# One fused kernel of two layers: low parts of w13 made inside the group norm, and projections ahead of the transposes in attention

## The chip, the cores and the metric

The kernel runs on one core of a Trainium2 chip. The metric is the device time of one execution in microseconds. The core has five engines that run their own instruction streams and wait for each other through semaphores: TensorE (PE; its weight loads are listed as PEld), VectorE (DVE), ScalarE (ACT), GpSimd (POOL) and SyncE (SP), which here only issues transfers.

## What is computed

The input is x, 4 images of 16x16 tokens with 192 channels, so 1024 tokens. The reference, cut to what matters:

```python
x = x + conv_moe(_gn(x))            # group norm; 8 experts, top 2, inner width 512, and a shared expert:
#   shared = _gelu(xf @ w1_w.T + w1_b) * (xf @ w3_w.T + w3_b) @ w2_w.T + w2_b
t = _to_tokens(x)
t = t + attention(_ln_t(t))         # 12 heads of 16 channels, 256 tokens per image:
#   att = softmax(q @ k.T * SCALE);  att = softmax(att * mask);  out = att @ v @ w_out + b_out
t = t + ffn_moe(_ln_t(t))           # 16 experts, top 2, inner width 384, and a shared expert
```

## The kernel before, in words

Everything is float32. The order of the work is written out by hand: each engine has one block of code, and its instructions run in that order.

**The head.** SyncE issues the loads in a row: x transposed (`x_t`), group means, constants, the gate, `w13` (w1 and w3 of the shared expert, 1 MB) and its biases `b13`, then the expert weights. Both of the latter two count on the semaphore `s_w13`. VectorE computes statistics per channel, TensorE turns them into group means and then group variances by small matmuls, ScalarE takes the root, and VectorE writes the normalized input `xn_t_room`, four pieces for each half of the tokens. The shared expert multiplies at full precision with three products of a high and a low part, so w13 and xn_t are each split: ScalarE copies the high part in a rounding type (`w13_stack` for the last 64 channels, `w13_high` for the first 128, `x0_high`), and VectorE subtracts it from the original to get the low part. In before the low parts of w13 are made by `w13_low_part` in two pieces (the first 128 columns and the rest), at the places "w_low" and "w_low_rest" of VectorE's list `plan`, behind x_low0 and behind the first half of the router's "best0". Unused short matmuls (`warm_up`) fill TensorE's pauses.

**Attention.** There are 48 heads over all images, taken in 24 pairs, numbered p from 0 to 23; four heads (two pairs) are a chunk, of which there are 12, three for each image. For a pair, TensorE makes the scores (two steps or more ahead), VectorE their maximum (`neg_maximum`), ScalarE the first exponential (`exp_scores`), VectorE divides and applies the mask (`attention`), TensorE transposes (`att_transpose`), and ScalarE takes the second exponential of the transposes (`exp_att`, line 848). Per chunk, TensorE then weighs the values (`weigh_values`), ScalarE copies the result (`out_copy`), TensorE gets the sums by token (`sums_by_token`), VectorE inverts them (`invert_sums`), GpSimd repeats them, TensorE transposes these (`spread_inverses`), and VectorE multiplies (`out_norm`). These stages lag the pairs by 1, 2 and 3 steps. When the three chunks of an image are ready, TensorE multiplies with the output weights (`project`, 4 steps behind), and VectorE adds that to x (`residual`). Project and spread_inverses use the same PSUM bank, so the spread of the next image waits until the residual has read it (`x_new`).

In before the project of an image stands behind the transposes of pair 9, 15 or 21, and its residual behind the attention work of the next pair. The last two pairs are written out by themselves: TensorE transposes pair 22 before the values of chunk 10 are weighed, and pair 23 before spread 9 and sums 10. The projection of the last image is cut in three parts (`project_last`), one for each chunk. `keep_busy` puts an unused 256-column matmul where TensorE would pause. Behind this come the layer norm (`ln_stats`, `ln_rows`), its transposes (`norm_transposes`, in two halves) and the second mixture of experts.

Of the kernel before, what the change touches and what calls it, by code (L numbers as in the profile page):

```python
# [21 lines left out]
ALU = mybir.AluOpType  # L22
# [7 lines left out]
P = 128  # L30
# [115 lines left out]
def build(nc, d, out):  # L146
    with ExitStack() as ctx:
# [317 lines left out]
        def image_at(p):  # L465
# [17 lines left out]
                 "expert", (2, 1), (3, 0), (3, 1), (4, 0), (4, 1), "slots", (5, 0), (5, 1), (6, 0), (6, 1), (7, 0), "first rows", (7, 1)],  # L483
                ["x_low0", "w_low", "best0", "w_low_rest", "best1", "top2", 0, "pads", "x_low1", "ended", 1, "expert", "blocks", 2, "places", 3,
                 "slots", 4, "weights", 5, "first weights", 6, "diag0", 7, "diag1"]),
# [293 lines left out]
        def _(act):  # L779

            act.wait_ge(var_ready, 1)
            nc.scalar.sqrt(grp_rstd[:], grp_rstd[:]).then_inc(std_ready, 1)
            act.wait_ge(s_w13, 32)
            nc.scalar.copy(w13_stack[0:REST], w13[0:REST, 1]).then_inc(w13_high_ready, 1)
            act.wait_ge(xn_t_ready, NCH * IMAGES // 2)
            for k in range(NCH):
                nc.scalar.copy(x0_high[:, k, 0:HALF], xn_t_room[:, k, 0:HALF]).then_inc(x0_high_ready, 1)
            nc.scalar.copy(w13_high[:], w13[:, 0]).then_inc(w13_high_ready, 1)
            act.wait_ge(xn_t_ready, NCH * IMAGES)
            for k in range(NCH):  # L790
                nc.scalar.copy(x0_high[:, k, HALF:], xn_t_room[:, k, HALF:]).then_inc(x0_high_ready, 1)

# [77 lines left out]
            for p in STEPS:  # L870
                if p + 2 < N_PAIRS:
                    exp_scores(p + 2)
                if p == N_PAIRS - 2:
                    exp_att(p)
                if chunk_at(p, VALUES) is not None:
                    out_copy(chunk_at(p, VALUES))
                if p == N_PAIRS:
                    act_std(act, 2, 0)
                if p < N_PAIRS and p != N_PAIRS - 2:
                    exp_att(p)  # L880
# [16 lines left out]
        def _(dve):  # L897
# [10 lines left out]
            for n in range(NCH * IMAGES):  # L908
                v.bn_aggr(chan_mv[:, n, :], chan_stats[:, n, :]).then_inc(chan_ready, 1)
            dve.wait_ge(gmean_ps, 1)  # L910
            go(v.tensor_copy(grp_mean[:], bank[:, 0, 0:NCH * IMAGES]))
            go(v.tensor_tensor(chan_dev[:], chan_mv[:, :, 0], grp_mean[:], ALU.subtract))
            go(v.tensor_tensor(chan_dev[:], chan_dev[:], chan_dev[:], ALU.mult))
            v.tensor_tensor(chan_dev[:], chan_dev[:], chan_mv[:, :, 1], ALU.add).then_inc(dev_ready, 1)
            dve.wait_ge(gvar_ps, 1)
            v.tensor_scalar(grp_rstd[:], bank[:, 0, 64:64 + NCH * IMAGES], 1e-5, None, ALU.add
# [3 lines left out]
            for img in range(IMAGES):  # L920
                for k in range(NCH):
# [3 lines left out]
                                    grp_rstd[:, n:n + 1], ALU.subtract, ALU.mult).then_inc(xn_t_ready, 1)  # L925

            def w13_low_part(start, end):


                dve.wait_ge(w13_high_ready, 1)  # L930
                v.tensor_tensor(w13_stack[REST:, :, start:end], w13[REST:, 1, :, start:end],
                                w13_stack[0:REST, :, start:end].bitcast(F32), ALU.subtract).then_inc(w13_low_ready, 1)
                dve.wait_ge(w13_high_ready, 2)
                v.tensor_tensor(w13_low[:, :, start:end], w13[:, 0, :, start:end],
                                w13_high[:, :, start:end].bitcast(F32), ALU.subtract).then_inc(w13_low_ready, 1)

# [289 lines left out]
            def stage(L, s):  # L1226
                if isinstance(s, int):
                    shared(L, s)
                elif s == "first weights":
                    dve.wait_ge(s_fc1, 32)  # L1230
                    dve.wait_ge(L.expert_ready, len(L.sizes))
                    copy_weights(L, 0, 0)
                    copy_weights(L, 1, 1)
                elif s == "w_low":
                    w13_low_part(0, P)
                elif s == "w_low_rest":
                    w13_low_part(P, I0)
# [98 lines left out]

            for p in range(N_PAIRS - 2):
                attention(p)
                if p == 0:
                    neg_maximum(2)  # L1340

                if p == 3:
                    neg_maximum(p + 3)
                if chunk_at(p, SUMS) is not None:
                    invert_sums(chunk_at(p, SUMS))
                if p and image_at(p - 1) is not None:

                    residual(image_at(p - 1))
                    neg_maximum(p + 3)
                if chunk_at(p, SPREAD) is not None:  # L1350
                    out_norm(chunk_at(p, SPREAD))
                if p != 3 and p + 3 < N_PAIRS and not (p and image_at(p - 1) is not None):
                    neg_maximum(p + 3)


            attention(N_PAIRS - 2)
            attention(N_PAIRS - 1)
            residual(IMAGES - 2)
            ln_stats(0)
            out_norm(N_CHUNKS - 3)  # L1360
            invert_sums(N_CHUNKS - 2)
            out_norm(N_CHUNKS - 2)
            invert_sums(N_CHUNKS - 1)
            out_norm(N_CHUNKS - 1)
            ln_rows(2, 0)
            residual(IMAGES - 1)
            ln_stats(1)
# [14 lines left out]
        def _(pe):  # L1382
# [53 lines left out]
            def shared(L, s, g):  # L1436
# [7 lines left out]
                if L.l == 0:  # L1444
# [4 lines left out]
                    if half == 0:  # L1449
                        pe.wait_ge(w13_low_ready, 4 if ic else 2)  # L1450
                    if ic == 0 and g == 0:
# [389 lines left out]
            def chunk_stages(p):  # L1841
# [6 lines left out]
                for lag, stage_of in stages if p < N_PAIRS else (stages[1], stages[0], stages[2]):  # L1848
                    if chunk_at(p, lag) is not None:
                        stage_of(chunk_at(p, lag))  # L1850

            def keep_busy(n, free=4):
# [6 lines left out]
            for p in range(N_PAIRS):  # L1859
                if p + 3 < N_PAIRS:  # L1860
                    scores(p + 3)
                if p >= N_PAIRS - 2:

                    pe.wait_ge(p2_ready, p)
                    att_transpose(p)
                    if p == N_PAIRS - 2:
                        weigh_values(chunk_at(p, VALUES))
                    else:
                        spread_inverses(chunk_at(p - 1, SPREAD))
                        sums_by_token(chunk_at(p, SUMS))  # L1870
                    continue
# [3 lines left out]
                att_transpose(p)  # L1875
                if image_at(p) is not None:

                    project(image_at(p))

            chunk_stages(N_PAIRS)  # L1880
            chunk_stages(N_PAIRS + 1)
            project_last((0,))
            chunk_stages(N_PAIRS + 2)
            project_last((1,))
            project_last((2,))
            keep_busy(1)
            norm_transposes(2, 0)
            keep_busy(2)
# [85 lines left out]
```

## Time and profile before

| | us |
|---|---|
| median of 3 runs | 411.88 |
| lowest and highest | 411.2 and 411.88 |
| the profiled execution | 411.2 |
| its span on the core | 409.2 |
| TensorE busy | 386.7 (94%) |
| VectorE busy | 271.4 (66%) |
| ScalarE busy | 192.6 (47%) |
| GpSimd busy | 127.9 (31%) |

The span is what the rows below cover, counted from its start; the rest of the time lies around it. A float32 matmul shows as two rows of TensorE, so "x12" are six matmuls. Busy rows of TensorE overlap one another; the distance of two starts tells more than a duration. Names in the rows are those of buffers: several small tensors lie inside the large `w_first` and `scratch`, and read as these. In rows of the timeline the bracket says how long the engine was idle before and what ended it.

### The profile page before, as it was taken

The numbers are of one execution on the slowest core, as the hardware profiler recorded it, in microseconds if no ns is written. First come the engines' busy times: TensorE is split into PE (matmuls) and PEld (weight loads), VectorE is DVE, ScalarE is ACT, GpSimd is POOL, SyncE is SP. The second block draws the span as 40 slices with busy tenths as digits, with TensorE's granted clock in tenths as the row PEclk, the third lists the DMA queues.
The fourth block names the chain that finished last, engine by engine and source line by source line (L and its number), as shares of the span: only waits on it lengthen the run. The fifth ranks groups of instructions, "written<-read, shape, count | busy, mean of one in ns | idle before, by whom it ended". The sixth has DMA issues, their size and how long they took to land.

```text
span 409.2 us, 8458 instructions
## 1 busy us (share of the span) xinstructions
PE 386.7 (94%) x2513; PEld 315.8 (77%) x2514; DVE 271.4 (66%) x711; ACT 192.6 (47%) x480; POOL 127.9 (31%) x136
## 2 busy tenths in 40 slices
PE   9999999999998999888888899998999999999995
PEld 4878899999988878666666578455778888888884
DVE  3887634533323887989898966754877777777734
ACT  1625242222221377989787864314444555544400
POOL 2002476676633000000000010022455555555520
PEclk9999999999999999999999999999999999999999
DMA  8995144511004970000000399800111111110007
GB/s 306 223 324 210 37 139 131 163 57 40 26 11 155 292 315 2 1 2 2 0 2 2 106 280 267 260 14 5 50 32 49 30 32 52 51 33 16 0 0 232
DMA packets 17627, 40.42 MB, mean 99 GB/s; under 512 B 5743, under 2 KB 10805, under 8 KB 17122
## 3 DMA queue, kind: packets, MB, share of 16 engines
q1 hardware_dynamic: 9378, 30.64, 24.3%
q0 software_dynamic: 5280, 6.85, 5.6%
q10 hardware_dynamic: 2944, 2.62, 2.0%
q8 instruction: 13, 0.21, 0.2%
q14 instruction: 12, 0.10, 0.1%
HBM read 37.19 MB, written 7.93 MB: 110 GB/s over the span
## 4 chain that ended last, share of the span: by engine, by line
PE 75%; DVE 7%; ACT 7%; DMA 5%; issue 3%; POOL 1%; DVEq 1%; ACTq 0%; POOLq 0%
PE bank L1555 13%; PE bank L1532 9%; PE bank L1527 8%; PE bank L1461 5%; PE bank L1776 5%; PE bank L1746 3%; PE bank L1457 3%; PE bank L1623 3%; DMA w_first<-y_rows 3%; PE bank L1793 3%; PE bank L1504 3%; PE bank L1543 2%; PE bank L1538 2%; PE bank L1537 2%; ACT xn_t L848 2%
## 5 line engine op out<-in xcount | busy, mean ns | idle before, releaser
L606 POOL DMA_INDIRECT rows<-xn_rows,slot_tok x56 | 58.6, 1046 | 116.0 <-DVE slot_tok L1044 60.2
L614 POOL DMA_INDIRECT y_rows<-y,slot_row x54 | 59.4, 1101 | 39.1 <-issue 18.0
L1555 PE MATMUL bank<-w_second,hid_t 128*128 x274 | 51.7, 327 | 0.7 <-DVE hid_t L1102 0.7
L1527 PE MATMUL bank<-rows_t,scratch 96*128 96x128 f32 (+1 forms) x368 | 45.2, 275 | 1.1 <-DVE scratch L1179 0.7
L1532 PE MATMUL bank<-w_first,rows_t 128*128 x124 | 45.3, 488 | 0.4 <-issue 0.4
L1527 PEld LDWEIGHTS bank<-rows_t,scratch 96*128 96x128 f32 (+1 forms) x368 | 43.9, 191 | 2.1 <-ACT rows_t L717 1.0
L1555 PEld LDWEIGHTS bank<-w_second,hid_t 128*128 128x128 f32 x274 | 43.5, 190 | 1.2 <-issue 1.1
L657 POOL COPY act_h<-o_inv 128x256 f32<-128x256 f32 x12 | 5.1, 425 | 113.0 <-DVE o_inv L1313 113.0
L730 ACT ACTIVATE act_g<-bank 128x384 f32<-128x384 f32 x31 | 15.2, 491 | 46.5 <-PE bank L1538 46.5
L1119 DVE TENSOR_TENSOR y<-bank,w_second 128x192 f32<-128x192 f32 x23 | 8.2, 358 | 39.3 <-PE bank L1555 37.4
L1277 DVE TENSOR_REDUCE neg_max<-bank 128x4 f32<-128x1024 f32 x24 | 28.9, 1203 | 1.7 <-PE bank L1725 1.3
L839 ACT ACTIVATE w_first<-bank,neg_max 128x256 f32<-128x256 f32 x64 | 29.5, 486 | 0.0
L1532 PEld LDWEIGHTS bank<-w_first,rows_t 128*128 128x128 f32 x124 | 21.2, 190 | 9.1 <-issue 0.9
L1303 DVE SCALAR_TENSOR_TENSOR w_first<-w_first,exp_inv,const 128x256 f32<-128x256 f32 x64 | 27.1, 484 | 0.6
L1102 DVE COPY hid_t<-bank 128x384 f32<-128x384 f32 x31 | 17.3, 557 | 15.0 <-PE bank L1543 10.3
L1179 DVE COPY scratch<-w_first 96x512 f32 (+1 forms) x46 | 17.7, 427 | 10.2 <-issue 10.2
L1107 DVE TENSOR_TENSOR act_h<-bank,act_g 128x384 f32<-128x384 f32 x31 | 17.3, 557 | 8.9 <-ACT act_g L730 8.5
L1461 PE MATMUL bank<-xn_t,sh 96*128 96x512 f32 x48 | 22.1, 602 | 0.0
L1504 PE MATMUL bank<-const,rows 128*128 128x128 f32 (+1 forms) x112 | 21.4, 272 | 0.0
L724 ACT ACTIVATE act_h<-bank 128x512 f32<-128x512 f32 x12 | 7.2, 597 | 29.3 <-PE bank L1527 26.8
L724 ACT ACTIVATE hid_t<-bank 128x512 f32<-128x512 f32 x11 | 6.6, 597 | 25.8 <-PE bank L1527 25.8
L1555 PE MATMUL bank<-w_second,act_h 128*128 x96 | 17.7, 327 | 0.8 <-DVE y L1119 0.8
(234 smaller groups left out, 874.8 us busy)
## 6 DMA issues: line engine op xcount, KB each, us to landing
w_first<-in_gate_up SPq DMA_DIRECT2D x16, 384.0 KB, 6.5
w_second<-in_down SPq DMA_DIRECT2D x1, 4608.0 KB, 17.8
w_first<-in_fc SPq DMA_DIRECT2D x1, 3072.0 KB
w_second<-in_fc SPq DMA_DIRECT2D x1, 3072.0 KB, 27.8
w_first<-in_gate_up_rest SPq DMA_DIRECT2D x16, 192.0 KB, 7.3
w_first<-in_x_t SPq DMA_DIRECT2D x2, 512.0 KB, 4.6
w_first<-in_w SPq DMA_DIRECT2D x1, 1024.0 KB, 6.2
w_first<-in_wqkv SPq DMA_DIRECT2D x1, 960.0 KB
```

What stands on the lines that cost most here:

```text
L606: pool.indirect_dma_start(rows[b % 2][:, 0:ROW[L.l]], None, xn_rows[L.l], bass.IndirectOffsetOnAxis(slot_tok[:, b:b + 1].bitcast(U32), 0), ...
L614: pool.indirect_dma_start(y_rows[L.l], bass.IndirectOffsetOnAxis(slot_row[:, b:b + 1].bitcast(U32), 0), y[b % 2][:], None, bounds_check=TO ...
L839: ins = nc.scalar.activation(e1[p % 3][:, q, :], bank[:, 2 * (p % 2) + q // 2, (q % 2) * 256:(q % 2 + 1) * 256], ACT.Exp, bias=neg_max[:, ...
L1179: v.tensor_copy(first_w[u][0:CH + k, k, :], w).then_inc(L.first_w_ready, 1)
L1277: v.tensor_reduce(neg_max[:, p % 4, :], bank[:, b:b + 2, :].rearrange("p b (a k) -> p (b a) k", a=2), AXX, ALU.max, negate=True).then_inc( ...
L1303: ins = v.scalar_tensor_tensor(e1[p % 3][:, q, :], e1[p % 3][:, q, :], exp_inv[:, p % 2, q:q + 1], mask, ALU.mult, ALU.mult)
L1461: ins = pe.matmul(bank[:, bk + s % 2, :], w[:, k, g, ic * P:(ic + 1) * P], xn_t[0:CH, k, t], start=(k == 0), stop=(k == NCH - 1))
L1504: ins = pe.transpose(bank[0:n, 0, tile(k)], rows[u][:, k * n:(k + 1) * n], ident)
L1527: ins = pe.matmul(bank[:, 5, tile(ic)], first_w[u][0:kr, k, tile(ic)], rows_t[0:kr, k, :], start=(k == 0), stop=(k == NCH - 1))
L1532: pe.matmul(bank[:, 5 + g, 0:I1], rows_t1, w(P, g * I1, I1), start=True, stop=False)
L1555: ins = pe.matmul(bank[:, 1, 0:C], hid[:, tile(ic)], w(P, ic * C, C), start=(ic == 0), stop=(ic == L.IC - 1))
L1776: ins = pe.transpose(bank[:, 4 + m, (kt * 2 + qt) * P:(kt * 2 + qt + 1) * P], e1[p % 3][:, 2 * m + qt, tile(kt)], ident)
```

## The change

It has two parts that don't touch each other.

In the head, ScalarE copies `w13_stack` and `w13_high` before it takes the root, and VectorE makes the low part of the stack (64x1024) right behind the statistics and the low parts of w13_high (two times 128x512) between the deviations and the variances. The two list entries are gone.

In attention, the written-out end is gone and all engines run through one loop. TensorE's `chunk_stages` now ends with the projection, so it stands ahead of the transposes of pair 9, 15 and 21. VectorE does the residual at the end of that same step, ahead of the attention work of the next pair. Pairs 22 and 23 take the order of all others, with a keep_busy more at four places, and the first two parts of the last projection are joined.

```diff
-                ["x_low0", "w_low", "best0", "w_low_rest", "best1", "top2", 0, "pads", "x_low1", "ended", 1, "expert", "blocks", 2, "places", 3,
+                ["x_low0", "best0", "best1", "top2", 0, "pads", "x_low1", "ended", 1, "expert", "blocks", 2, "places", 3,
...
+            act.wait_ge(s_w13, 32)
+            nc.scalar.copy(w13_stack[0:REST], w13[0:REST, 1]).then_inc(w13_high_ready, 1)
+            nc.scalar.copy(w13_high[:], w13[:, 0]).then_inc(w13_high_ready, 1)
             act.wait_ge(var_ready, 1)
             nc.scalar.sqrt(grp_rstd[:], grp_rstd[:]).then_inc(std_ready, 1)
-            act.wait_ge(s_w13, 32)
-            nc.scalar.copy(w13_stack[0:REST], w13[0:REST, 1]).then_inc(w13_high_ready, 1)
...
+            dve.wait_ge(w13_high_ready, 1)
+            v.tensor_tensor(w13_stack[REST:], w13[REST:, 1], w13_stack[0:REST].bitcast(F32), ALU.subtract
+                            ).then_inc(w13_low_ready, 1)
             dve.wait_ge(gmean_ps, 1)
...
+            dve.wait_ge(w13_high_ready, 2)
+            for g in range(2):
+                v.tensor_tensor(w13_low[:, g], w13[:, 0, g], w13_high[:, g].bitcast(F32), ALU.subtract
+                                ).then_inc(w13_low_ready, 1)
             dve.wait_ge(gvar_ps, 1)
...
+            for p in STEPS:
+                if p < N_PAIRS:
+                    attention(p)
                 if p == 0:
                     neg_maximum(2)
+                if p == N_PAIRS:
+                    ln_stats(0)
...
-                if p and image_at(p - 1) is not None:
-
-                    residual(image_at(p - 1))
-                    neg_maximum(p + 3)
                 if chunk_at(p, SPREAD) is not None:
                     out_norm(chunk_at(p, SPREAD))
...
+                if image_at(p) is not None:
+                    residual(image_at(p))
...
+                if image_at(p) == IMAGES - 1:
+                    project_last((HC - 1,))
+                elif image_at(p) is not None:
+                    project(image_at(p))
...
-                if p >= N_PAIRS - 2:
+                if p == N_PAIRS - 1:
 
                     pe.wait_ge(p2_ready, p)
                     att_transpose(p)
-                    if p == N_PAIRS - 2:
-                        weigh_values(chunk_at(p, VALUES))
-                    else:
-                        spread_inverses(chunk_at(p - 1, SPREAD))
-                        sums_by_token(chunk_at(p, SUMS))
+                    chunk_stages(p)
+                    keep_busy(1, 1)
                     continue
...
             chunk_stages(N_PAIRS)
+            keep_busy(1)
             chunk_stages(N_PAIRS + 1)
-            project_last((0,))
+            keep_busy(1)
+            project_last(tuple(range(HC - 1)))
             chunk_stages(N_PAIRS + 2)
-            project_last((1,))
-            project_last((2,))
             keep_busy(1)
+            chunk_stages(N_PAIRS + 3)
```

**VectorE in the head.** `w_stack` and `w_low` are w13_stack and w13_low, `chan_dev` is the deviation from the group mean. Before, from the last statistics on:

```order
L909 BN_AGGR chan_mv<-chan_stats 128x2 x7
L911 COPY grp_mean<-bank 128x8 [waits group_mean_in_psum]
L912 TENSOR_TENSOR chan_dev<-chan_mv,grp_mean 128x8 [waits dve_own]
L913 TENSOR_TENSOR chan_dev<-chan_dev 128x8 [waits dve_own]
L914 TENSOR_TENSOR chan_dev<-chan_dev,chan_mv 128x8 [waits dve_own]
L916 TENSOR_SCALAR grp_rstd<-bank 128x8 [waits group_var_in_psum]
L919 RECIPROCAL grp_rstd<-grp_rstd 128x8 [waits std_ready]
```

and now:

```order
L906 BN_AGGR chan_mv<-chan_stats 128x2 x7
L909 TENSOR_TENSOR w_stack<-w_first,w_stack 64x1024 [waits w13_high_ready]
L912 COPY grp_mean<-bank 128x8 [waits group_mean_in_psum]
L913 TENSOR_TENSOR chan_dev<-chan_mv,grp_mean 128x8 [waits dve_own]
L914 TENSOR_TENSOR chan_dev<-chan_dev 128x8 [waits dve_own]
L915 TENSOR_TENSOR chan_dev<-chan_dev,chan_mv 128x8 [waits dve_own]
L918 TENSOR_TENSOR w_low<-w_first,w_high 128x512 [waits w13_high_ready]
L918 TENSOR_TENSOR w_low<-w_first,w_high 128x512
L921 TENSOR_SCALAR grp_rstd<-bank 128x8 [waits group_var_in_psum]
L924 RECIPROCAL grp_rstd<-grp_rstd 128x8 [waits std_ready]
```

Three subtractions that wait for ScalarE's copies now stand between the statistics and the root.

**ScalarE in the head.** `w_high` is w13_high, `x_high` is x0_high. Before:

```order
L782 ACT_TABLE_LOAD
L782 ACTIVATE grp_rstd<-grp_rstd 128x8 [waits var_ready]
L784 CAST w_stack<-w_first 64x1024 [waits w13_loaded]
L787 CAST x_high<-xn_t 128x512 [waits xn_t_ready]
L787 CAST x_high<-xn_t 128x512
L788 CAST w_high<-w_first 128x1024
```

and now:

```order
L782 ACT_TABLE_LOAD
L782 CAST w_stack<-w_first 64x1024 [waits w13_loaded]
L783 CAST w_high<-w_first 128x1024
L785 ACT_TABLE_LOAD
L785 ACTIVATE grp_rstd<-grp_rstd 128x8 [waits var_ready]
L790 CAST x_high<-xn_t 128x512 [waits xn_t_ready]
```

Both copies moved ahead of the root, and a second table load stands between them and it.

**TensorE at pairs 21 and 22.** L1803 is sums_by_token, L1776 att_transpose, L1835 project, L1793 weigh_values. Before:

```order
L1803 MATMUL bank<-const,w_first 128x4 [waits o_raw_ready,p2_ready]
L1803 MATMUL bank<-const,w_first 128x4
L1776 MATMUL bank<-const,w_first 128x128 [waits att_ready]
L1776 MATMUL bank<-const,w_first 128x128 x7
L1835 MATMUL bank<-w_first 128x192 [waits o_ready]
L1835 MATMUL bank<-w_first 128x192 x5
L1776 MATMUL bank<-const,w_first 128x128 [waits att_ready,p2_ready]
L1776 MATMUL bank<-const,w_first 128x128 x7
L1793 MATMUL bank<-g_sh,w_first 32x256 [waits inverse_sums_ready,o_raw_ready,p2_ready]
```

and now (L1784 sums, L1816 project, L1757 transposes, L1796 spread, L1774 values):

```order
L1784 MATMUL bank<-const,w_first 128x4 [waits o_raw_ready,p2_ready]
L1784 MATMUL bank<-const,w_first 128x4
L1816 MATMUL bank<-w_first 128x192 [waits o_ready]
L1816 MATMUL bank<-w_first 128x192 x5
L1757 MATMUL bank<-const,w_first 128x128 [waits att_ready]
L1757 MATMUL bank<-const,w_first 128x128 x7
L1796 MATMUL bank<-const,act_h 128x128 [waits x_updated,inverse_sums_repeated,p2_ready]
L1796 MATMUL bank<-const,act_h 128x128
L1774 MATMUL bank<-g_sh,w_first 32x256 [waits inverse_sums_ready,o_raw_ready,p2_ready]
```

Project moved ahead of the transposes of pair 21, and a spread and the values stand where the transposes of pair 22 stood; these come behind the values.

## Rows read from the trace of the kernel before

**Rows 1.** The page, part 1: busy time, share of the span, instructions by engine.

```profile
PE 386.7 (94%) x2513; PEld 315.8 (77%) x2514; DVE 271.4 (66%) x711; ACT 192.6 (47%) x480; POOL 127.9 (31%) x136
```

**Rows 2.** Timeline of the head: start, us, engine, line, operation, [idle before <-releaser].

```profile
3.80 0.43 SPq L545 DMA_DIRECT2D b<-in_b  x1
...
5.41 0.34 PEld L1623 LDWEIGHTS bank<-ones 128*128 128x128 f32 x1 [0.52 <-issue]
...
6.92 0.19 PEld L1623 LDWEIGHTS bank<-ones 128*128 128x128 f32 x1 [0.24 <-issue]
...
9.54 1.10 PE L1623 MATMUL bank<-ones 128*128 128x512 f32 x2
9.72 0.17 DVE L911 COPY grp_mean<-bank 128x8 f32<-128x8 f32 x1 [1.21 <-PE bank L1635]
...
11.46 2.40 PE L1623 MATMUL bank<-ones 128*128 128x256 f32 x10
11.64 0.17 DVE L916 TENSOR_SCALAR grp_rstd<-bank 128x8 f32<-128x8 f32 x1 [1.15 <-PE bank L1635]
...
11.95 1.03 ACT L784 CAST w_stack<-w_first 64x1024 fp32r<-64x1024 f32 x1
```

**Rows 3.** Transfers: out<-in, queue, count, KB, us from issue to landing.

```profile
b<-in_b SPq DMA_DIRECT2D x1, 4.0 KB, 6.4
```

**Rows 4.** Timeline behind the normalization: VectorE's subtractions, a table load, second logits.

```profile
14.91 1.29 DVE L941 TENSOR_TENSOR x_low<-xn_t,x_high 128x512 fp32r<-128x512 f32 x2
...
16.88 1.28 ACT L794 ACT_TABLE_LOAD   x1
...
18.33 0.95 DVE L931 TENSOR_TENSOR w_stack<-w_first,w_stack 64x768 fp32r<-64x768 f32 x1
...
20.49 0.19 DVE L951 COPY logit<-bank 128x32 f32<-128x32 f32 x1 [0.21 <-PE bank L1431]
```

**Rows 5.** TensorE at the end of image 0: transposes of pair 9, spread, transposes of pair 10.

```profile
192.32 1.07 PE L1776 MATMUL bank<-const,w_first 128*128 128x128 f32 x8
...
196.25 0.41 PE L1815 MATMUL bank<-const,act_h 128*128 128x128 f32 x2 [0.24 <-DVEq L1335]
...
197.59 1.09 PE L1776 MATMUL bank<-const,w_first 128*128 128x128 f32 x8
```

**Rows 6.** TensorE at the end of attention: transposes, project, transposes, values, spread.

```profile
235.06 1.07 PE L1776 MATMUL bank<-const,w_first 128*128 128x128 f32 x8
235.97 2.12 PE L1835 MATMUL bank<-w_first 128*128 128x192 f32 x12
237.92 1.04 PE L1776 MATMUL bank<-const,w_first 128*128 128x128 f32 x8
...
242.32 0.41 PE L1793 MATMUL bank<-xn_t,w_first 128*32 128x256 f32 x2 [0.60 <-ACT g_sh L848]
...
245.36 0.41 PE L1815 MATMUL bank<-const,act_h 128*128 128x128 f32 x2
```

**Rows 7.** ScalarE at the end of image 0: second exponentials of pairs 9 and 10.

```profile
193.49 1.04 ACT L848 ACTIVATE scratch<-bank 128x1024 f32<-128x1024 f32 x1
...
198.72 1.02 ACT L848 ACTIVATE xn_t<-bank 128x1024 f32<-128x1024 f32 x1 [0.62 <-PE bank L1776]
```

**Rows 8.** VectorE there: attention work of pair 10 begins, and the residual behind it.

```profile
193.71 0.17 DVE L1301 RECIPROCAL exp_inv<-exp_sum 128x4 f32<-128x4 f32 x1
...
195.50 0.55 DVE L1328 TENSOR_TENSOR x_tok<-x_tok,bank 128x384 f32<-128x384 f32 x1
```

**Rows 9.** ScalarE at the end of attention: the second exponential of pair 23.

```profile
241.20 1.02 ACT L848 ACTIVATE g_sh<-bank 128x1024 f32<-128x1024 f32 x1 [0.80 <-PE bank L1776]
```

**Rows 10.** TensorE behind it: last projection, keep_busy, transposes of the second half.

```profile
245.60 1.59 PE L1823 MATMUL bank<-w_first 128*128 128x192 f32 x8
247.03 0.59 PE L1857 MATMUL bank<-const 128*128 128x256 f32 x2
...
251.34 1.13 PE L1692 MATMUL bank<-const,xn_tok 128*96 128x128 f32 x8 [0.15 <-DVE xn_tok L1223]
```

More of the change, by code:

```diff
@@ L779, in _ @@
         def _(act):
+            act.wait_ge(s_w13, 32)
+            nc.scalar.copy(w13_stack[0:REST], w13[0:REST, 1]).then_inc(w13_high_ready, 1)
+            nc.scalar.copy(w13_high[:], w13[:, 0]).then_inc(w13_high_ready, 1)
             act.wait_ge(var_ready, 1)
             nc.scalar.sqrt(grp_rstd[:], grp_rstd[:]).then_inc(std_ready, 1)
-            act.wait_ge(s_w13, 32)
-            nc.scalar.copy(w13_stack[0:REST], w13[0:REST, 1]).then_inc(w13_high_ready, 1)
[L785 to L791, printed above, removed]
+            for half in range(2):
+                act.wait_ge(xn_t_ready, NCH * IMAGES // 2 * (half + 1))
+                t = slice(half * HALF, (half + 1) * HALF)
+                for k in range(NCH):
+                    nc.scalar.copy(x0_high[:, k, t], xn_t_room[:, k, t]).then_inc(x0_high_ready, 1)
             act.wait_ge(filled, 1)
@@ L872, in _ @@
                     exp_scores(p + 2)
-                if p == N_PAIRS - 2:
-                    exp_att(p)
                 if chunk_at(p, VALUES) is not None:
@@ L878, in _ @@
                     act_std(act, 2, 0)
-                if p < N_PAIRS and p != N_PAIRS - 2:
+                if p < N_PAIRS:
                     exp_att(p)
@@ L925, in _ @@
                                     grp_rstd[:, n:n + 1], ALU.subtract, ALU.mult).then_inc(xn_t_ready, 1)
[L927 to L935, printed above, removed]
             def x_low_part(half):
@@ L1233, in stage @@
                     copy_weights(L, 1, 1)
[L1234 to L1237, printed above, removed]
                 elif s in ("x_low0", "x_low1"):
@@ L1335, in residual @@
                 dve.sem_inc(x_new, 1)
-            for p in range(N_PAIRS - 2):
-                attention(p)
+            for p in STEPS:
+                if p < N_PAIRS:
+                    attention(p)
                 if p == 0:
                     neg_maximum(2)
+                if p == N_PAIRS:
+                    ln_stats(0)
                 if p == 3:
@@ L1345, in _ @@
                     invert_sums(chunk_at(p, SUMS))
-                if p and image_at(p - 1) is not None:
-                    residual(image_at(p - 1))
-                    neg_maximum(p + 3)
                 if chunk_at(p, SPREAD) is not None:
                     out_norm(chunk_at(p, SPREAD))
-                if p != 3 and p + 3 < N_PAIRS and not (p and image_at(p - 1) is not None):
+                if p == N_PAIRS + 2:
+                    ln_rows(2, 0)
+                if p != 3 and p + 3 < N_PAIRS:
                     neg_maximum(p + 3)
[L1356 to L1366, printed above, removed]
+                if image_at(p) is not None:
+                    residual(image_at(p))
             ln_stats(1)
@@ L1449, in shared @@
                     if half == 0:
-                        pe.wait_ge(w13_low_ready, 4 if ic else 2)
+                        pe.wait_ge(w13_low_ready, 3)
                     if ic == 0 and g == 0:
@@ L1861, in _ @@
                     scores(p + 3)
-                if p >= N_PAIRS - 2:
+                if p == N_PAIRS - 1:
                     pe.wait_ge(p2_ready, p)
                     att_transpose(p)
-                    if p == N_PAIRS - 2:
-                        weigh_values(chunk_at(p, VALUES))
-                    else:
-                        spread_inverses(chunk_at(p - 1, SPREAD))
-                        sums_by_token(chunk_at(p, SUMS))
+                    chunk_stages(p)
+                    keep_busy(1, 1)
                     continue
@@ L1875, in _ @@
                 att_transpose(p)
-                if image_at(p) is not None:
-                    project(image_at(p))
             chunk_stages(N_PAIRS)
+            keep_busy(1)
             chunk_stages(N_PAIRS + 1)
-            project_last((0,))
+            keep_busy(1)
+            project_last(tuple(range(HC - 1)))
             chunk_stages(N_PAIRS + 2)
-            project_last((1,))
-            project_last((2,))
             keep_busy(1)
+            chunk_stages(N_PAIRS + 3)
             norm_transposes(2, 0)
```

## The prediction

> **What bounds the kernel now.** I read the page first. TensorE is busy for 386.7 us of a span of 409.2 [rows 1], so a change is worth something only where it holds TensorE up or lets it start earlier. I then read the timeline at the three places that the change touches: the first 21 us, one end of an image inside attention, and the last three pairs of attention with the normalization behind them. In each the reader is to look for the instruction for which TensorE waits.
>
> At the head TensorE can do nothing useful before xn_t exists, and xn_t hangs on a thin chain: statistics, group means, variance, root. VectorE waits 1.21 us for the group means and 1.15 us for the variances [rows 2]. Those are idle slots on an engine that is itself on the path. In attention TensorE and ScalarE hand one pair after the other to each other: transposes, the second exponential, the chunk's stages, transposes. What stands between two groups of transposes is paid in full.
>
> **Part 1, the head.** The change puts two ScalarE copies of w13 ahead of the root, and VectorE's three subtractions into its two idle slots. When do the data come? The wait is for w13 and b13; b13 is issued at 3.80 and lands 6.4 us later, at 10.2 [rows 2, 3]. ScalarE's 64x1024 copy takes 1.03 [rows 2]: done at 11.25. VectorE, which was free at 9.72 - 1.21 = 8.5, now stands in its queue until then. The 64x1024 subtraction isn't in the trace; 64x768 takes 0.95 [rows 4], so it is between 0.95 and 1.27 (4/3 of it). I take 1.25, since the next size down is near it. It ends at 12.5, and the group means are copied at about 12.55 in place of 9.72 [rows 2]: +2.8 us. What is queued behind the waiting instruction is the whole normalization, and TensorE waits for that.
>
> The four small operations that follow took until 11.64 - 1.15 = 10.49, that is 0.77; they now end at 13.3. Behind them stand two subtractions of 128x512, at the price of the two of x_low, 1.29 together [rows 4]. They run while TensorE makes the variances (1.15): only 0.14 shows. So the variance is read at 14.6 in place of 11.64, +2.95; with the launch times I take **+2.9**. ScalarE meanwhile does its second copy (1.04 at most, by the first) and a table load, which the new order needs again ahead of the root. At 1.28 [rows 4] it ends at 11.25 + 1.04 + 1.28 = 13.6, 1 us ahead of the variance: hidden. If that cover is gone it costs up to 1.28.
>
> What is taken away later is worth nothing: VectorE loses about 2.7 us of subtractions before it reads the second logits, yet at that point it already waited 0.21 us for TensorE [rows 4]. From the logits on TensorE is the one that is late, and everything behind, gathers and stores too, waits on events and moves along. Bounds of this part: +0.2 if the data were there by 8.5 (1.25 - 1.21 + 0.14), +4.2 with the table load bare.
>
> **Part 2, the ends of images 0 and 1.** Before, project stood behind the transposes of pair 9, which start at 192.32 [rows 5], under ScalarE's exponential of that pair. It is 12 rows of TensorE, and from its first row to the group behind it are 237.92 - 235.97 = 1.95 us [rows 6]. Now it stands ahead of them: transposes at 192.32 + 1.95 = 194.27. The exponential follows the start of transposes by 198.72 - 197.59 = 1.13 [rows 5, 7], so at 195.40 in place of 193.49. But before, that early exponential was largely wasted: pair 10's spread waited for the residual until 196.25 [rows 5]. The residual (0.55 [rows 8]) now comes before pair 10's attention work on VectorE and is done by 195.0. The new gate is the exponential itself: the stage behind it starts 242.32 - 241.20 = 1.12 later [rows 6, 9], at 196.5. From spread to transposes 197.59 - 196.25 = 1.34 [rows 5], then 1.13: the exponential of pair 10 at 198.95 in place of 198.72, **+0.2** per image, +0.4 for the two. VectorE's attention work for pair 10 now starts at 195.0 and takes 195.50 - 193.71 = 1.8 [rows 8], ending at 196.8, under the 197.85 at which it is needed. Bounds: -1.6 each if project were hidden after all; +1.95 each if nothing came back.
>
> **Part 3, the end of attention.** I follow it on the clock of before. Project of pair 21 takes the place of the transposes at 235.06 [rows 6]; these start at 237.0, and the exponential at 238.13. Before, it had run under project, and pair 22's transposes followed project directly at 237.92 [rows 6]. Now nothing covers it, and spread and values, which need it, stand ahead of those transposes: spread at 238.13 + 1.12 = 239.25, transposes of 22 at 240.6 (+1.34), exponential 241.7. Transposes of 23 wait for that one and start 1.1 later at 242.8; exponential of 23 at 243.9, in place of 241.20 [rows 9]: +2.7. Of this 1.95 is project, and the rest is a chain that ran two pairs ahead and now runs one after the other.
>
> Then the last two chunks. Before, from values of chunk 11 (242.32) to spread of chunk 11 (245.36) took 3.04 [rows 6]. Now values start at 245.05, and between them and that spread come two keep-busy matmuls (2.40 / 5 = 0.48 each at most, by the filler of the same width in the head [rows 2]) and two parts of the projection together, which take 247.03 - 245.60 = 1.43 at most [rows 10], where one part stood. I get sums at 246.9, filler and projection until 249.1, spread at 249.1: +3.7. VectorE's statistics of the first half lie ahead of this, from about 244.5 to 246.3, and hide. From here the order is as before, out_norm, last projection, rows, residual, statistics, so the second half's transposes move from 251.34 [rows 10] to 255.05: **+3.7**. Bounds: +1.95 if only project shows; +4.6 if both fillers and the larger projection add 1.9 to the 2.7.
>
> **The sum.** 2.9 + 0.4 + 3.7 = 7.0 us. The profiled execution took 411.2 us, with 2.0 outside its span; the other two runs shown took 411.88, which is the median. 411.2 + 7.0 = 418.2, 411.88 + 7.0 = 418.9; I forecast **418.7**.
>
> **The rivals.**
> (a) The clock drops in the new idle. TensorE's filler ends at 9.54 + 1.10 = 10.64 [rows 2], and the next matmuls, which followed it directly, now come at 13.3: 2.7 us with nothing. In the first microseconds, at the lower of the two levels, a 512-column filler row came every 0.34 + 0.52 = 0.86 us; at the higher level every 0.19 + 0.24 = 0.43 [rows 2]. If the clock fell, the ten filler rows behind the variances (2.1 us at a start every 0.21) would take twice that, and the logits some 0.7 more: +2.8, 421.5. For it: TensorE doesn't pause as long anywhere in before. Against it: it was busy until just ahead of the pause, and has matmuls again right behind it. Chance 0.10.
> [...]
> (b) w13 is there earlier than the landing says, and the head costs 0.2: 411.7 + 0.2 + 0.4 + 3.7 = 416.0. For it: before shows only that it was there by 11.95. Chance 0.06.
> (c) At the end of attention only project shows, because the early transposes bought nothing: 2.9 + 0.4 + 1.95 = 5.3, 417.0. Chance 0.12.
> (d) Image ends give nothing back, since VectorE comes too late for pair 10: +1.7 more twice, 422.1. It decides once attention work for pair 10 ends after 197.85. Chance 0.05.
> (e) Not slower: project, placed where TensorE would wait for VectorE anyway, is hidden at all three image ends, and the earlier residual frees the spread. Each of the first two then gains 1.6, and at the end 3.7 - 1.95 - 1.6 = 0.15 is left: 2.9 - 3.2 + 0.15 = -0.1, 411.6. It decides from the point where VectorE's work for pair 9 ends after project, near 194.3. Against it: TensorE started those transposes right behind the sums, at 192.32 [rows 5]. Chance 0.04. That the change doesn't do what it says I count as nothing: the order of instructions shows all moves.
>
> **How the numbers follow.** The forecast has 0.63. The range must reach (a), (c), (b) and some of (d): 416.0 to 422.0. Faster or slower counts from 0.2%, 0.8 us, about what a measurement of this kernel can tell. Only (e) ends near no change; I split it and add a little for what I don't see: faster 0.03, same 0.03, slower 0.94.
>
> **What would show it.** Head: the copy of grp_mean near 12.5, the root near 14.8, a table load that ends before it, logits 2.9 later than before. Image ends: residual ahead of pair 10's attention work, and exponentials of pairs 9 and 10 that start 3.5 apart, where it was 198.72 - 193.49 = 5.2 [rows 7]. End: exponentials of 21, 22 and 23 some 3.6 apart and then 2.2, and 3.7 us more up to the second half's transposes. The prediction is wrong if VectorE's first subtraction starts before 11, if the clock falls in the head, or if the stretch from pair 20 to the second half's transposes grows by less than 2 us.

## The result and the profile after

| | us | TensorE's granted clock, mean |
|---|---|---|
| before, median of 5 (410.39 to 411.89) | 411.88 | |
| after, median of 5 (420.14 to 425.29) | 424.07 | 0.98 to 0.992 |
| after, the profiled execution | 421.82 (span 419.7) | 0.992 |

The changed kernel is slower: ratio 1.0283, 95% interval 1.0226 to 1.034. I had forecast 418.7 with a range up to 422.0, so the direction is right and the size is not: 5.4 us are missing, and the time lies outside the range.

In the profile after I looked first at the granted clock of TensorE, which the page gives in 40 slices:

```profile
PEclk9699999999999999999999999999999999999999
```

In before it read 9 throughout. The second slice, 10.5 to 21 us, now reads 6. That is the head, so here is its timeline, all engines, with the same columns as [rows 2]:

```profile
9.37 1.10 PE L1604 MATMUL bank<-ones 128*128 128x512 f32 x2
...
10.20 1.04 ACT L782 CAST w_stack<-w_first 64x1024 fp32r<-64x1024 f32 x1 [8.18 <-DMA b<-in_b]
...
11.28 1.22 DVE L909 TENSOR_TENSOR w_stack<-w_first,w_stack 64x1024 fp32r<-64x1024 f32 x1 [2.94 <-ACT w_stack L782]
12.21 1.28 ACT L785 ACT_TABLE_LOAD   x1
12.53 0.17 DVE L912 COPY grp_mean<-bank 128x8 f32<-128x8 f32 x1
...
13.36 1.87 PE L1616 MATMUL bank<-chan_dev,w_first 128*128 128x4 f32 x8 [2.88 <-DVE chan_dev L915]
...
15.08 4.19 PE L1604 MATMUL bank<-ones 128*128 128x256 f32 x10
15.26 0.17 DVE L921 TENSOR_SCALAR grp_rstd<-bank 128x8 f32<-128x8 f32 x1 [0.76 <-PE bank L1616]
15.46 0.21 ACT L785 ACTIVATE grp_rstd<-grp_rstd 128x8 f32<-128x8 f32 x1 [1.97 <-DVE grp_rstd L921]
...
19.10 1.85 PE L1412 MATMUL bank<-gate,xn_t 128*128 128x8 f32 x16
```

Up to the copy of grp_mean the steps stand where the working put them: ScalarE's copy begins at 10.20 when b13 lands, VectorE waits for it 2.94 us, subtracts in 1.22 (1.25 expected) and copies the means at 12.53 (12.55 expected). The table load ends at 13.49, hidden. Then TensorE, after 2.88 us with nothing, takes 1.87 for the eight rows of the variances and 4.19 for the ten filler rows that took 2.40 in before [rows 2]. The logits start at 19.10; in before they started at 13.85. That is +5.25 where 2.9 was forecast. The windows of TensorE in the same execution (from:to, their length, busy time and rows, granted clock, DMA share, GB/s) say why:

```profile
10.00:11.00 1.00, 0.47 (x2) 1.00 1.39 350
11.00:12.00 1.00, 0.00 (x0) 0.94 1.09 229
12.00:15.00 3.00, 1.65 (x8) 0.50 1.06 229
15.00:18.00 3.00, 3.00 (x9) 0.50 1.04 218
18.00:19.00 1.00, 1.00 (x4) 0.65 0.29 66
19.00:20.00 1.00, 1.00 (x11) 1.00 1.57 360
```

The clock fell to the lower level (1.2 in place of 2.4 GHz) within the pause, shortly before 12, and stayed there until some 18.7: 0.06 / 0.50 of a microsecond, 6 whole ones and 0.70, together 6.8 us, although TensorE had work from 13.4 on. This is rival (a), and one of the signs of being wrong that the prediction names.

The end of image 0 stands as forecast. TensorE and VectorE (the window around pair 9; L1816 is project, L1757 the transposes, L1796 spread, L1319 the residual):

```profile
198.17 0.61 PE L1784 MATMUL bank<-const,w_first 128*128 128x4 f32 x4 [0.45 <-ACT g_sh L847]
198.64 2.20 PE L1816 MATMUL bank<-w_first 128*128 128x192 f32 x12
200.67 1.04 PE L1757 MATMUL bank<-const,w_first 128*128 128x128 f32 x8
...
202.83 0.44 PE L1796 MATMUL bank<-const,act_h 128*128 128x128 f32 x2 [0.45 <-ACT scratch L847]
```

```profile
200.87 0.55 DVE L1319 TENSOR_TENSOR x_tok<-x_tok,bank 128x384 f32<-128x384 f32 x1 [0.76 <-PE bank L1816]
201.57 0.18 DVE L1292 RECIPROCAL exp_inv<-exp_sum 128x4 f32<-128x4 f32 x1
```

The spread no longer waits for the residual, as it did in [rows 5], but for the exponential. ScalarE's second exponentials of pairs 8, 9 and 10:

```profile
197.10 1.02 ACT L847 ACTIVATE g_sh<-bank 128x1024 f32<-128x1024 f32 x1 [0.47 <-PE bank L1757]
...
201.75 1.03 ACT L847 ACTIVATE scratch<-bank 128x1024 f32<-128x1024 f32 x1 [1.81 <-PE bank L1757]
...
205.33 1.02 ACT L847 ACTIVATE xn_t<-bank 128x1024 f32<-128x1024 f32 x1 [0.47 <-PE bank L1757]
```

Pairs 9 and 10 are 3.58 apart (3.5 forecast), 8 and 10 are 8.23. In before pair 10 started at 198.72 [rows 7] and pair 8 here:

```profile
190.77 1.02 ACT L848 ACTIVATE g_sh<-bank 128x1024 f32<-128x1024 f32 x1 [0.47 <-PE bank L1776]
```

These are 7.95 apart: so +0.28 for the image (+0.2 forecast). Image 1 shows the same 8.23.

At the end of attention, ScalarE's exponentials of pairs 20 to 23, and behind them TensorE's transposes of the second half:

```profile
240.40 1.02 ACT L847 ACTIVATE g_sh<-bank 128x1024 f32<-128x1024 f32 x1 [0.47 <-PE bank L1757]
...
245.06 1.02 ACT L847 ACTIVATE scratch<-bank 128x1024 f32<-128x1024 f32 x1 [1.81 <-PE bank L1757]
...
248.63 1.02 ACT L847 ACTIVATE xn_t<-bank 128x1024 f32<-128x1024 f32 x1 [0.62 <-PE bank L1757]
...
250.84 1.02 ACT L847 ACTIVATE g_sh<-bank 128x1024 f32<-128x1024 f32 x1 [1.19 <-PE bank L1757]
```

```profile
261.81 1.13 PE L1673 MATMUL bank<-const,xn_tok 128*96 128x128 f32 x8 [0.41 <-DVE xn_tok L1218]
```

The last three are 3.57 and 2.21 apart (3.6 and 2.2 forecast). From pair 20 to those transposes are 21.41 us. In before its pair 20 started at 233.52, and 251.34 [rows 10] less that is 17.82: +3.6 against 3.7.

```profile
233.52 1.02 ACT L848 ACTIVATE g_sh<-bank 128x1024 f32<-128x1024 f32 x1 [0.47 <-PE bank L1776]
```

The chain of work that ended last (start, us, work) now holds all three projects, 2.06 us each, at 198.78, 220.44 and 242.09. The last one:

```profile
242.09 2.06 PE bank L1816 x12
```

The second half's transposes are thus 10.47 later than before, and the last gather that the core waits for is 10.50 later (406.62, in before 396.12). The bookkeeping of this execution: head 5.25, of which 2.9 is delay; attention 0.28 + 0.28 + 3.6; and some 1 us more inside the blocks between 22 and 190 us, 0.6 of it one wait of TensorE that ends at 95.52 and that before does not have, for which I have no cause (no stretch there is below full clock).

### The profile page after: what moved, and what is told of

Its sections match the earlier page's. It is cut to its first block, busy times and chain, and to the rows that moved or that the text cites. A ratio compares the mean times of both kernels' runs of the same rounds, so it can differ in the third digit from the quotient of the medians.

```text
span 419.7 us, 8471 instructions
## 1 busy us (share of the span) xinstructions
PE 391.0 (93%) x2519; PEld 318.8 (76%) x2520; DVE 271.2 (65%) x710; ACT 194.3 (46%) x481; POOL 126.9 (30%) x136
## 4 chain that ended last, share of the span: by engine, by line
PE 78%; ACT 7%; DMA 5%; DVE 5%; issue 2%; SPq 1%; DVEq 1%; ACTq 0%; POOLq 0%
PE bank L1536 14%; PE bank L1508 10%; PE bank L1513 9%; PE bank L1757 6%; PE bank L1442 5%; PE bank L1727 3%; PE bank L1774 3%; PE bank L1438 3%; DMA w_first<-y_rows 3%; PE bank L1485 3%; PE bank L1524 3%; PE bank L1519 2%; PE bank L1518 2%; ACT xn_t L847 2%; ACT scratch L847 2%
```

## The experiments

Each edit is given against the kernel before unless it says otherwise. To read the times: in the runs of before itself that shared these chips, those with a mean granted clock of 0.999 or 1.0 took 409.9 to 411.5, around 410.4. The others lay at 411.6 to 417.5, with a mean of 0.996 or less. I take 410.4 for a full-clock before.

**The attention part alone.** The change's second part, with the head as before.

> The change's attention part alone, head as before. Working theory: attention costs what the two traces show, 4.2 us (0.28 at the ends of images 0 and 1 each, 3.6 at the end), so about 416.0 against 411.9, ratio 1.010, with a spread as small as before's 1.5 us, since the clock never falls. Rival: the attention part also carries some of the spread of the changed kernel (5 us between its runs); then the runs lie between 415 and 420.

417.38 (415.7 to 421.09), ratio 1.0158 (1.0117 to 1.0198). This is 7.0 above a full-clock before, where delays of 4.2 were expected; the mean clock was 0.984 to 0.996. In its profiled execution (418.19) the windows of TensorE show two places at the lower level:

```profile
11.00:12.00 1.00, 1.00 (x7) 0.69 1.57 328
12.00:14.00 2.00, 2.00 (x6) 0.50 0.76 164
14.00:15.00 1.00, 1.00 (x4) 0.60 1.47 328
...
255.00:257.00 2.00, 1.59 (x15) 1.00 0.92 235
257.00:258.00 1.00, 1.00 (x7) 0.57 0.96 292
258.00:260.00 2.00, 2.00 (x6) 0.50 1.06 227
260.00:261.00 1.00, 1.00 (x3) 0.72 1.04 270
```

One is behind the end of attention. TensorE has three waits of 1.11 us there, but the last of them ended at 244.72, some 12 us before the clock fell; the wait right ahead of the fall is one of 0.41:

```profile
256.83 1.63 PE L1680 MATMUL bank<-const,xn_tok 128*96 128x128 f32 x8 [0.41 <-DVE xn_tok L1221]
```

The other is the head, which this kernel shares with before. I had named neither.

**The head part alone.**

> The change's head part alone, attention as before. Working theory: 2.9 us of delay of the normalization, plus TensorE's clock at its lower level for 6 us or more, 2.3 us and up: 417 to 421 (ratio 1.012 to 1.022), with a granted clock of 0.98 to 0.992 and the changed kernel's spread of 5 us. Rival: the clock costs nothing by itself and the runs agree within 1.5 us near 414.8.

416.98 (416.25 to 419.28), ratio 1.015 (1.0124 to 1.0177). No run had full clock: four at 0.992 (416.25 to 417.47), two at 0.983 (419.08 and 419.28). The profiled one is of the latter:

```profile
10.00:14.00 4.00, 1.79 (x10) 0.97 0.84 179
14.00:20.00 6.00, 6.00 (x20) 0.50 1.13 251
20.00:26.00 6.00, 6.00 (x23) 0.50 0.86 224
26.00:28.00 2.00, 2.00 (x9) 0.64 1.00 422
28.00:30.00 2.00, 2.00 (x18) 1.00 0.89 381
```

TensorE waited 2.21 us, then was busy all the time from 14 on, and still had the lower level for some 13.7 us.

**The head part with the pause filled.** The same, and behind the group means three more unused matmuls:

```diff
-            warm_up(1, 4 * P)
+            warm_up(4, 4 * P)
```

> The head part alone, with three more 512-column filler matmuls behind the group means, 2.6 us, so that TensorE's pause of 2.9 us shrinks to 0.3. Nothing else moves. If the pause brings the clock down, it now stays at its upper level (0.999), the runs agree within 1.5 us, and only the delay of 2.9 is left: 414.8, ratio 1.007. If instead the excess over 2.9 comes from the delay itself (transfers and gathers that meet each other differently), it stays near 417 to 421.

413.09 (412.6 to 414.61), ratio 1.0051 (1.0035 to 1.0068), clock 1.0 in all six. The delay alone is therefore 413.09 - 410.4 = 2.7 (2.9 forecast), and the clock cost the unfilled head 3.9 at the median. More work on TensorE made the kernel faster.

**The pause without the delay.** The kernel before, with TensorE's fillers behind the group means and behind the variances taken out; no step of the computation moves.

```diff
-            warm_up(1, 4 * P)
             pe.wait_ge(dev_ready, 1)
             group_mean(64, chan_dev).then_inc(gvar_ps, 1)
-            warm_up(5, 2 * P)
```

> Before, without its fillers behind the group means and behind the group variances; nothing of the change is in it, and no data come later. TensorE then has pauses of about 0.9 and 2.2 us with 1 us of small matmuls between. If a pause here is what brings the clock down, the granted clock falls to 0.98 to 0.99 as in the changed kernel and the time rises by 1 to 4 us, to 413 to 416. If the change's lateness of data is needed for the loss, it stays at 411.9.

415.06 (414.81 to 415.77), ratio 1.0098 (1.0078 to 1.0117), clock 0.987 or 0.988 in all. Nothing useful is later, and it costs 4.7. Its windows are at the lower level for about 10.2 us:

```profile
10.00:12.00 2.00, 1.05 (x8) 0.96 1.13 247
12.00:16.00 4.00, 2.25 (x11) 0.50 0.93 205
16.00:20.00 4.00, 4.00 (x14) 0.50 1.09 238
20.00:22.00 2.00, 2.00 (x9) 0.50 1.10 229
22.00:24.00 2.00, 2.00 (x18) 0.98 0.69 148
```

**The pause at another place.** The head part, with VectorE's subtraction of the stack moved from ahead of the group means to behind the deviations:

```diff
-            dve.wait_ge(w13_high_ready, 1)
-            v.tensor_tensor(w13_stack[REST:], ...)
             dve.wait_ge(gmean_ps, 1)
...
             v.tensor_tensor(chan_dev[:], chan_dev[:], chan_mv[:, :, 1], ALU.add).then_inc(dev_ready, 1)
+            dve.wait_ge(w13_high_ready, 1)
+            v.tensor_tensor(w13_stack[REST:], ...)
             dve.wait_ge(w13_high_ready, 2)
```

> The kernel before with the head's part of the change, but VectorE's 64x1024 subtraction stands behind the deviations and no longer ahead of the group means. Group means and the matmuls of the variances then run as before (means copied near 9.7, those matmuls near 10.5, no pause of TensorE there). VectorE waits for ScalarE's first copy until 11.25, subtracts 1.25 + 1.29, and reads the variances near 13.8, where before did at 11.64: +2.15 in place of the +2.9 of the head alone. TensorE's pause moves: its ten filler rows end near 13.9 and the logits come near 16. Theory (the time of the head is delay plus the clock that falls in a pause of 2 us or more, wherever it stands): delay 2.15 and some 3 to 5 us of half clock behind the pause, 415.5 to 417.5. Rival (only a pause that is followed by the tiny 4-column matmuls lowers the clock): granted clock 1.0 in the head and 412.5.

415.06 (413.95 to 416.18), ratio 1.0091 (1.0064 to 1.0118). The variances are read at 13.80, exactly as expected, and TensorE's pause is now between the filler and the logits:

```profile
11.67 2.40 PE L1616 MATMUL bank<-ones 128*128 128x256 f32 x10
16.00 2.91 PE L1424 MATMUL bank<-gate,xn_t 128*128 128x8 f32 x16 [1.92 <-DVE xn_t L931]
```

The clock fell behind it all the same, at about 16.7 for 6.8 us. The ten runs fall in two groups, 413.95 to 414.43 and 415.69 to 416.18, with medians 1.5 and 3.4 above 410.4 + 2.15. No run is at full clock, so the rival, in which only a pause ahead of the 4-column matmuls counts, is out; the logits behind this pause are thin too, 8 columns each. My sum for the clock (3 to 5) was a little high for this pause.

**The whole change, head filled.** The kernel after with the filler of the experiment above.

> The whole change with the head's pause filled (three more 512-column fillers behind the group means). Theory: the head then costs its 2.9 us of delay alone, attention 4.2, and what the clock takes in the thin end of attention is left: runs from 417.4 (clock never down) to 421, granted clock 0.99 to 1.0. Rival (the head's pause is the only place where the clock falls): all runs within 1 us of 417.4.

417.24 (417.11 to 419.11), ratio 1.0155 (1.0131 to 1.0179), clock 1.0 in five of six runs; the sixth, 419.11, has 0.996. TensorE's logits in its profiled execution:

```profile
14.39 2.40 PE L1604 MATMUL bank<-ones 128*128 128x256 f32 x10
16.78 1.92 PE L1412 MATMUL bank<-gate,xn_t 128*128 128x8 f32 x16
```

16.78 less 13.85 is 2.93, the 2.9 of the sum. Three unused matmuls bring 424.07 down by 6.8. The whole change was 12.2 above the runs of before measured with it, and this kernel is 5.7 above its own.

**The attention part with its end filled, and the whole change with both fillers.** In the end of attention, unused matmuls stand where TensorE waits 1.11 us, and one behind the first logits; the second kernel has the head's filler too.

```diff
                 if p == N_PAIRS - 1:

+                    keep_busy(2, 1)
                     pe.wait_ge(p2_ready, p)
                     att_transpose(p)
...
+                if p == N_PAIRS - 2:
+                    pe.wait_ge(e1_ready, N_PAIRS)
+                    keep_busy(2, 1)
                 chunk_stages(p)
```

> The attention part alone, with two 256-column fillers each in the pauses ahead of the spread of pair 22 and ahead of the transposes of pair 23, and one behind the first logits of layer 1. TensorE idles 1.1, 1.1 and 0.4 us there. Theory (these pauses let the clock down): about 414.5 to 415.7 in all runs, against 415.7 to 421 without the fillers. Rival (the falls come from the head, which is as in before, or from work that is too light as well as from pauses): the same scatter as without them. If the fillers themselves delay the chain, up to 0.5 us more in every run.

> The whole change with both sets of fillers. Theory: what is left is delay alone, 2.9 + 4.2 on 410.3 (before's runs at full clock): 417.4, with a granted clock of 1.0 and a spread under 2 us. Rival: some of the loss is neither delay nor clock; then it stays above 419.

Attention part: 415.04 (414.28 to 415.31), ratio 1.0089 (1.0069 to 1.0108). Whole change: 417.31 (416.82 to 418.14), ratio 1.0151 (1.0128 to 1.0174). The clock was 0.999 or 1.0 in every run of both. The second agrees with the head-filled kernel to 0.1, so in the whole change the head is where the clock mattered: its end alone, left unfilled, cost one run of six a fall. That the end's fillers held up the clock of the attention part is not shown. The attention part alone was measured on another chip, and a kernel with the same three waits of 1.11 us, unfilled, kept full clock in six of ten runs on this one (below). Its 6.9 above a full-clock before are the 7.0 of the sum.

**Images 0 and 1 alone.** Project ahead of the transposes and the residual at the end of the step for these two only.

> Before, with project ahead of the transposes and the residual at the end of the same step for images 0 and 1 alone; head, image 2 and the last pairs as before. Theory: 0.28 us per image by the trace (8.2 us between the exponentials of pairs 8 and 10 where before has 7.95), so 0.6 us in all: 411.0 at full clock, ratio 1.0014. Rival (project is exposed in full): 1.7 us each, 413.8.

411.92 (410.43 to 416.86), ratio 1.0017 (0.9975 to 1.0059): no difference in the time. Its five runs with a clock of 0.999 or 1.0 have a median of 410.92, 0.5 above a full-clock before. In the trace pair 8 starts at 189.65 and pair 10 at 197.88, 8.23 again, so the +0.28 is there and too small for the clock's scatter. Rival (d), 1.7 for each image, is out.

**The end of attention without its fillers, and with a shorter project.** Both are the attention part alone. The first leaves the keep-busy matmuls out and the last projection in three parts as in before; the second runs only the first of three chunks of image 2's projection and leaves the other two out of that image's result:

```diff
+                last = HC if img < IMAGES - 2 else 1
...
-                    for k in range(HC):
+                    for k in range(last):
```

> The attention part alone, without the keep-busy matmuls that it adds and with the three parts of the last projection apart, as in the kernel before. My sum put 3.7 us on the end of attention, of which 2.7 came from the order of pairs 22 and 23 and the rest, about 0.9, from two fillers and the joined parts. Theory: from the exponential of pair 20 to the second half's transposes 20.5 us, where the whole attention part showed 21.4 and before 17.8; the three last exponentials 3.6 and 2.2 apart as with the whole part. Rival: fillers and joined parts fill idle time only, and the stretch stays at 21.4. The clock: TensorE waits more here, so if it is the waits there that lower it, it falls again behind them, and the time lies at 413.5 plus 2 to 5 us.

> The attention part alone, with the projection of image 2 cut to the first of its three chunks (so 4 of its 12 rows; the other two chunks are left out of that image's result). Theory (the projection ahead of pair 21's transposes is paid in full): the exponentials of pairs 20 and 21, 4.66 apart with the whole change, are 1.3 us nearer (two thirds of 1.95), and the stretch from pair 20 to the second half's transposes is 20.1 where it was 21.4. Rival (TensorE would wait at that place anyway, for VectorE's attention work of pair 21): no more than 0.3 us less. The time itself is the attention part's, 417.4, less 1.3 and with its scatter by the clock.

414.02 (413.57 to 415.76) and 413.68 (412.85 to 417.98). In the first, pair 20 starts at 233.21 and the second half's transposes at 253.78, 20.57 apart (20.5 expected). The clock did not do what I expected: six of the ten runs had full clock (413.57 to 414.07) and four 0.996, although the profiled execution, at full clock, has the three waits of 1.11 us. These waits alone do not bring the clock down, and 413.7, the median of the six, is the 410.4 plus the 3.3 of delay that the stretches give (2.75 and twice 0.28). The second's exponentials of pairs 20 and 21:

```profile
235.50 1.02 ACT L848 ACTIVATE g_sh<-bank 128x1024 f32<-128x1024 f32 x1 [0.47 <-PE bank L1764]
...
238.85 1.02 ACT L848 ACTIVATE scratch<-bank 128x1024 f32<-128x1024 f32 x1 [0.50 <-PE bank L1764]
```

3.35 in place of 4.66, so 1.3 of project gone is 1.3 gained, and the whole stretch is 20.11 (20.1 expected). Project is paid in full, and 0.8 of the 3.6 is fillers and the joined parts.

**A firmer head for the kernel before.** Seven unused matmuls in place of six ahead of the group means, nothing else; meant as the version that beats both.

> The kernel before with seven instead of six filler matmuls ahead of the group means, none of the change. In one execution of the attention part, whose head is that of before, TensorE waited 0.47 us between this filler and the group means, and its clock fell for 4 us from 11.3 on; in the profiled execution of before there was no such wait. Theory (the scatter of before between 410.3 and 412, with single runs at 416, is this pause, which comes and goes with the arrival of x): clock 1.0 in all runs, 410.3 or 0.2 more for the longer filler, with no run above 411.5. Rival (the falls have another cause): the same scatter as before.

410.88 (410.36 to 411.73), ratio 0.9986 (0.9959 to 1.0012): no measurable gain. All 12 runs had a clock of 0.999 or 1.0, while 15 of the 35 runs of before beside it had 0.996 or less. The falls are gone, though one run is above my 411.5. That the head of before can lose the clock is seen in two profiled executions that share it. In the attention part alone TensorE waited 0.47 us ahead of the group means and the clock fell at about 11.4; with the shorter project it waited 0.23, and the clock fell at about 11.7:

```profile
11.00:12.00 1.00, 1.00 (x7) 0.84 0.62 131
```

Why short pauses lower the clock in some executions only stays open: the head-filled whole change waited 0.58 at that place, with the longer filler behind it, and kept full clock. Whether before also loses the clock behind attention I did not see, as its only profiled execution had no fall.

## Why the prediction was wrong

**Part 1, the head: right.** Each step landed within 0.1 us up to the copy of the means, the table load was hidden, and the delay is 2.93 in the trace at full clock, 2.7 in the time.

**Part 2, images 0 and 1: right.** +0.28 each against +0.2; the exponential became the gate, as worked out.

**Part 3, the end of attention: right.** +3.6 against 3.7. The split was slightly off: project and order 2.75, fillers and joined parts 0.8.

**The sum: right as a sum of delays** (6.9 against 7.0 once the clock is held up).

**Rival (a), the clock: the step that failed,** in its chance, its place and its size.
- *The chance.* The sum put nothing in for the clock. I gave (a) 0.10, with the argument that TensorE "was busy until just ahead of the pause, and has matmuls again right behind it". Neither kept the clock up. Of the whole change, the head part alone and the pause alone, no run had full clock. In the profiled execution the granted clock was 0.50 behind 2.88 us with nothing. The Trainium skill, "TensorE: Matmul & The Clock Gate", section "Why this matters for your kernels", asks that long pauses between bursts of matmuls be avoided. The pauses here are shorter than those that it warns of, and the measurement decides. My argument against it had no row behind it: nothing in before showed what the clock does after a pause of 2 us.
- *The size.* I priced the lower level for the filler rows and the logits, +2.8, and at nothing behind them. For the start of the logits in the profiled execution that was near: 5.25 - 2.93 = 2.3. At the median it was not: even 421.5, the time of (a), is 2.6 short. But the lower level lasted 3.4, 6.8, 10.2 or 13.7 us in the windows above, whatever TensorE did meanwhile, and each microsecond of it cost about half of one: 10.2 us cost 4.7, and in the head alone 13.7 cost 6.1, and the four runs at 0.992, which by that mean spent some 6.6 us at the lower level, lost 3.3 (416.4 less 413.09). The runs of after fit this: at a mean of 0.992 they took 420.14 and 421.44, which is 2.8 and 4.1 above the filled kernel, at 0.984 and 0.98 424.07 to 425.29, 6.8 to 8.0 above.
- *The place.* I looked for idle time in the head only. The end of attention got thinner too, and in the profiled execution of the attention part alone the clock fell behind it as well, for 3.4 us. What brought it down there stays open.

So 424.07 is 410.4, plus 6.9 of delays, plus 6.8 of clock. The forecast stood on 411.7, which is 1.3 above a full-clock before; that is why only 5.4 of the 6.8 show as missing. Whether the runs of after at 0.984 and 0.98 have one long stretch in the head, as the head part alone had, or a second place, was not seen: its profiled execution is one of 0.992, with the 6.8 us in the head.

**Rivals (b), (c), (d) and (e)** are out: the copy started at 10.20; project and the chain both show; the image ends give back all but 0.28; and pair 9's transposes waited for nothing but project.

## What to carry to other kernels

When a change lets TensorE pause anywhere, price the clock beside the delay: time at the lower level costs about half of itself, and here it outlasted the pause by 5 to 14 us. The cheapest test of the cause, and here in the head the cure, is to lengthen TensorE's filler by as much as its wait grew. Compare runs by their granted clock before reading differences of one per cent.

## What I had not expected of the hardware

Waits that showed as 1.92 to 2.88 us in the profiled executions went with a lower mean clock in all 26 runs of the four kernels that have them (the whole change 6, the head part 6, the pause moved 10, the pause alone 4), and busy windows (6.00 of 6.00 us, twice) ran at 0.50 behind them. A few executions of before, with no part of the change, show the same loss in their mean clock (0.983 to 0.988, 414.8 to 417.5 us), so the unchanged kernel stands at the edge of it.
